# A graph network of four layers: layer two's table as pairs of 64-row products, a written-out count of edges, and rectification and factor in one operation

## The chip, the cores and the metric

The kernel runs on one core of a Trainium2 chip. That core has a matrix engine (TensorE, PE in the rows; its weight loads are PEld), a vector engine (VectorE, DVE), a scalar engine (ScalarE, ACT), a general engine (GpSimd, POOL), a synchronising engine that issues transfers (SyncE, SP) and 16 DMA engines between the on-chip memory (SBUF) and the main memory (HBM). TensorE writes to an accumulation memory (PSUM) of eight banks, each 128 partitions by 512 float32. The metric is the device time of one execution in microseconds.

## The reference

3,125 nodes have 64 features each; 103,125 edges, sorted by target node, carry a type out of 16, a type out of 8 and a weight. Four layers run one after the other on the node array `x`, each on a normalised and rectified copy of it:

```python
h = jnp.maximum(_layernorm(x, axis=-1), 0.0)
x = x + _L0_gnn_ref(h, src, dst, edge_type_8, edge_weight1, ...)   # layer one
...
x = x + _L1_gnn_ref(h, L1_gnn_weight, edge_weight1, src, dst, edge_type_16)   # layer two
...
# inside layer two:
transformed = jnp.einsum('nd,rdo->nro', h, weight)    # 3125 x 16 x 64
msg = transformed[src, rel_type] * norm
agg = jax.ops.segment_sum(msg, dst, num_segments=n_nodes)
return jax.nn.relu(agg)
```

Layer one is the same with 8 types, a bias and a self loop. Layer three sums neighbours' rows with degree factors, and layer four is an attention over the edges. `_layernorm(x)` is `(x - m) / sqrt(v + eps)`, so the rectified copy is max(x - m, 0) times a positive factor as well as max of the product.

## The kernel before, in words

Nodes stand in 25 windows of 128 (`NW = 25`). The 103,125 edges are packed into 832 tiles of up to 128 edges of one target window (`T = 832`), which are worked off in 52 groups of 16. Every engine has its own program, written out by hand, and engines wait for each other by semaphores; nothing is reordered by a scheduler.

**Start.** DVE clears some tiles (`w1_sb[D:P]` among them, L1470), normalises layer one's input (`norm_dve`), and turns the edge lists into records. It then counts how many of each partition's 806 edges fall into each of the windows: a loop of 4 turns with 7 comparisons each (L1511 to L1520), where the window number comes from a tile `buckets` that each turn copies from `iota`. Beside it PE multiplies layer one's table in 25 windows and ACT copies it out of PSUM (`take_table`, L803). When both the table's last copy and the count are done, PE sums the counts over the partitions (L1428, L1429). From them DVE works out where each tile starts; then SP loads the records of each group (L427), and POOL starts to gather.

**An edge pass (layers one and two).** POOL gathers, for each tile, 128 rows of the layer's table from HBM (L560), one indirect DMA a tile. DVE builds one-hot matrices (L853, L858, L862) and multiplies the gathered rows by the edge weights (L865), PE multiplies one-hot matrices to count pairs of windows for layer three (L628) and to sum the messages into the accumulators `acc` (L637), and ACT empties the pair counts (L509, L514).

**Between the passes.** `update_dve` adds `acc` to `xs`, `norm_dve` normalises: after the reciprocal deviation in `stat[:, 2, :]`, L771 multiplies the centred copy `cs` by it into `hs`, and L773 takes the maximum with 0 (for layer four L776 does it twice, into the two halves of `twice`). PE clears the four banks of `acc` (L583), turns `hs` window by window (L568, 25 products of a 128 x 64 block with the identity) and DVE copies the turned rows to `hT` (L787): feature i of a node stands on partition i, partitions 64 to 127 hold a bias row of ones (partition 64) and zeros. POOL writes those two before its second pass (L1414, L1416, semaphore `s_last_row`). Then `node_pe` multiplies the table: for each window two products over all 128 partitions into two of the four banks of `work` (L600), `w1_sb` being the right side with its lower half zero. DVE copies the even windows out (L801) and ACT the odd ones (L803), 1,024 columns each; SP stores each to HBM in order of windows (`store_table`, L391, 512 KB), out of four buffers in turn (`piece`). A buffer is written again when the store of four windows ago has landed (`lay.stored`). POOL gathers when all 25 stores have landed.

The weights of layer two come by SP's queue behind the records of layer one (`late_weights`, L440). After the table `edge_pe` waits for the last copies, fills the four banks of `work` with zeros (L613), and tells DVE by `lay.tile` that it may write one-hot matrices.

## Time and profile before

| | us |
|---|---|
| median of 3 runs | 3935.39 (3931.87 to 3936.98) |
| the profiled execution | 3935.72 |
| its span, first to last instruction | 3933.9 |
| PE busy, span's share | 3131.6, 80% |
| POOL busy | 2539.5, 65% |
| DVE busy | 2377.9, 60% |
| ACT busy | 518.5, 13% |

The profiled execution lies 1.8 us above its span, which is what stands before the first and behind the last instruction. In the span, layer one's edge pass runs from about 90 to 1202 us, layer two's from 1272 to 2401 us, layer three from there to 2608 us, and layer four to the end. The times of the rows further down count from the span's start. In a timeline a row is: start, length, engine, line, operation, what it writes and reads, how many in a row, and in brackets how long the engine had been idle before it and what ended that.

### The profile page before, as it was taken

The page shows a single profiled execution, that of the slowest core. Times are in us where ns is not written, and L with a number is a line of the kernel's source. Part 1 is how long each engine was busy: PE and PEld are TensorE (multiplying, and loading weights), DVE is VectorE, ACT ScalarE, POOL GpSimd, SP SyncE. Part 2 cuts the span into 40 slices and gives each one's busy share as a digit, 9 for nine tenths or more (in the row PEclk, how much of TensorE's full clock was granted, in tenths as well). Part 3 has the DMA queues.
Part 4 walks back from the last instruction along what each step waited for, and adds up shares of the span by engine and source line. Part 5 has one row for each costly group of instructions (what it writes and reads, how often), then busy time and mean ns, then how long its engine had stood idle before and what let it go on. Part 6 is the DMA issues. An engine that isn't in the chain of part 4 may idle for free.

```text
span 3933.9 us, 91440 instructions
## 1 busy us (share of the span) xinstructions
PE 3131.6 (80%) x31308; PEld 2820.4 (72%) x31309; DVE 2377.9 (60%) x4418; ACT 518.5 (13%) x1848; POOL 2539.5 (65%) x2530
## 2 busy tenths in 40 slices
PE   4888888888887778888888776878888888888883
PEld 2788888878884778777878775345777777777772
DVE  7777777777774677767777774234444444444434
ACT  2111122112112111111211111001000000000000
POOL 1777777777771777777777772004777777777741
PEclk8898988988898888988888887887555555555555
DMA  4222232111124111111111116524222222222220
GB/s 122 46 46 45 46 54 49 43 42 51 43 42 146 42 41 41 41 40 44 45 40 41 41 41 182 202 98 171 75 77 71 76 77 71 75 77 71 75 37 22
DMA packets 246952, 264.16 MB, mean 67 GB/s; under 512 B 175552, under 2 KB 176448, under 8 KB 246640
## 3 DMA queue, kind: packets, MB, share of 16 engines
q0 software_dynamic: 80688, 112.24, 13.8%
q1 hardware_dynamic: 154182, 109.13, 9.0%
q10 hardware_dynamic: 12026, 42.13, 2.8%
q8 instruction: 25, 0.41, 0.0%
q14 instruction: 31, 0.25, 0.0%
HBM read 185.50 MB, written 77.77 MB: 67 GB/s over the span
## 4 chain that ended last, share of the span: by engine, by line
POOL 49%; issue 22%; PE 10%; SPq 10%; DVE 5%; DMA 2%; ACT 1%; POOLq 0%; DVEq 0%; ACTq 0%
POOL kvT L560 29%; POOL scratch L1242 20%; SPq L427 8%; PE acc L664 3%; SPq L423 1%; PE work L1008 1%; PE work L600 1%; PE work L1020 1%; PE acc L637 1%; PE work L628 1%; DMA kvT<-table,stage_row 1%; DMA scratch<-counts 1%; DVE scratch L858 0%; DVE scratch L1517 0%; DVE scratch L1033 0%
## 5 line engine op out<-in xcount | busy, mean ns | idle before, releaser
L560 POOL DMA_INDIRECT kvT<-table,stage_row x1664 | 1681.7, 1011 | 617.3 <-issue 527.9
L628 PE MATMUL work<-scratch 128*128 128x128 bf16 x20800 | 1349.5, 231 | 253.0 <-ACT work L514 159.4
L628 PEld LDWEIGHTS work<-scratch 128*128 128x128 bf16 x20800 | 1310.1, 104 | 290.9 <-issue 289.8
L1242 POOL DMA_INDIRECT scratch<-table,stage_row x832 | 831.3, 999 | 576.1 <-DMA table<-evac 308.2
L858 DVE TENSOR_SCALAR scratch<-iotas,stage_f 128x1664 bf16<-128x1664 f16 x1664 | 1038.7, 684 | 228.8 <-PE work L628 211.5
L637 PE MATMUL acc<-kvT,scratch 128*128 128x65 f32 x3328 | 503.3, 322 | 154.9 <-DVE kvT L865 132.8
L637 PEld LDWEIGHTS acc<-kvT,scratch 128*128 128x128 f32 x3328 | 487.6, 237 | 172.5 <-issue 172.5
L1195 PE MATMUL acc<-kvT,scratch 128*128 128x68 f32 x1664 | 368.7, 423 | 70.7 <-issue 70.7
L1195 PEld LDWEIGHTS acc<-kvT,scratch 128*128 128x128 f32 x1664 | 358.9, 332 | 80.0 <-issue 80.0
L1164 PE MATMUL work<-q_parts,scratch 128*128 x2496 | 323.6, 232 | 75.8 <-issue 72.2
L1164 PEld LDWEIGHTS work<-q_parts,scratch 128*128 128x128 bf16 x2496 | 259.7, 104 | 148.8 <-issue 92.0
L509 ACT ACTIVATE digits<-work 128x512 f32<-128x512 f32 (+1 forms) x175 | 83.0, 555 | 1825.3 <-PE work L628 1825.3
L865 DVE TENSOR_TENSOR kvT<-kvT,early 128x1024 f32<-128x1024 f32 x104 | 127.2, 1223 | 297.3 <-DMA kvT<-table,stage_row 296.9
L853 DVE TENSOR_TENSOR scratch<-iotab,local 128x512 bf16<-128x512 bf16 x416 | 284.5, 684 | 20.7 <-DVE stage_f L846 15.5
L1110 DVE TENSOR_TENSOR kvT<-scratch,work 128x1024 f32<-128x1024 f32 x52 | 63.5, 1220 | 331.2 <-DMA scratch<-table,stage_row 331.2
L862 DVE CAST scratch<-scratch 128x512 f32<-128x512 bf16 x416 | 212.6, 511 | 0.0
L523 ACT ACTIVATE junk<-digits 128x128 bf16<-128x128 f32 x625 | 192.6, 308 | 18.1
L1202 PEld LDWEIGHTS work<-mark,kvT 128*68 128x68 f32 x1664 | 194.8, 233 | 0.0
L1202 PE MATMUL work<-mark,kvT 128*68 128x2 f32 x1664 | 193.8, 251 | 0.0
L1128 DVE TENSOR_TENSOR kvT<-scratch,kvT 128x1024 f32<-128x1024 f32 x52 | 63.7, 1225 | 158.5 <-ACT kvT L1221 158.5
L664 PE MATMUL acc<-scratch,recs 128*128 128x512 f32 (+1 forms) x350 | 141.9, 567 | 3.3 <-DMA scratch<-counts 3.3
L1097 DVE TENSOR_TENSOR scratch<-iota,masked 128x512 f32<-128x512 f32 x208 | 130.4, 688 | 7.6
(246 smaller groups left out, 1434.3 us busy)
## 6 DMA issues: line engine op xcount, KB each, us to landing
kvT<-table,stage_row POOLq DMA_INDIRECT x1664
scratch<-locals_t SPq DMA_DIRECT2D x52, 512.0 KB
counts<-digits ACTq DMA_DIRECT2D x25, 832.0 KB
scratch<-counts SPq DMA_DIRECT2D x25, 832.0 KB, 7.8
counts<-digits ACTq DMA_DIRECT2D x25, 768.0 KB
scratch<-counts SPq DMA_DIRECT2D x25, 768.0 KB, 7.1
recs<-records SPq DMA_DIRECT2D x832, 2.0 KB
table<-evac SPq DMA_DIRECT2D x26, 512.0 KB, 2.6
```

The lines of the kernel that those rows point to most:

```text
L427: sp.dma_start(recs[:, bass.ds(g.n * G + k, 1), :].rearrange("p o r -> p (o r)"), records[bass.ds(starts[k], P), :]).then_inc(s_recs[g.hal ...
L560: pool.indirect_dma_start(ring[:, h, j, 0:D], None, table, bass.IndirectOffsetOnAxis(stage_row[h][:, j:j + 1], 0)).then_inc(lay.gathered[h ...
L628: last = nc.tensor.matmul(bank(s // 4)[:, s % 4 * P:(s % 4 + 1) * P], wide[(h * G + j) % WIDE][:, s * P:(s + 1) * P], hotb[h][:, j, :], st ...
L637: last = nc.tensor.matmul(acc[:, bass.ds(offs_[j], DW)], hot[h][:, j, :], ring[:, h, j, :], start=False, stop=False, skip_group_check=True)
L664: last = nc.tensor.matmul(acc[:, g % 4 * BANK:g % 4 * BANK + many * P], twin(i * SW + j), block_in[i][:, 0:many, j * P:(j + 1) * P], start ...
L853: nc.vector.tensor_tensor(hotb[g.half][:, few, :], iotab[:, :].unsqueeze(1).broadcast_to([P, WB, P]), local[:, bass.ds(g.n * G + b * WB, W ...
L858: last = nc.vector.tensor_scalar(wide[(g.half * G + j) % WIDE], iotas[:, :], stage_f[g.half][:, 0, j:j + 1], None, ALU.is_equal)
L862: nc.vector.tensor_copy(hot[g.half][:, few, :], hotb[g.half][:, few, :])
L1164: last = nc.tensor.matmul(work[:, BANK + j * D:BANK + (j + 1) * D], hotT[:, j, :], q_parts[:, i, bass.ds(offsets[j], D)], start=(i == 0), ...
L1195: nc.tensor.matmul(acc[:, bass.ds(offsets[j], AW)], inner[g.half][:, j, :], msg[g.half][:, j, :], start=False, stop=False, skip_group_chec ...
L1202: last = nc.tensor.matmul(bank(3)[0:AW, 2 * j:2 * j + 2], msg[g.half][:, j, :], mark[g.half][:, j, :], start=True, stop=True)
L1242: pool.indirect_dma_start(rows3[h][:, j, :], None, table3, bass.IndirectOffsetOnAxis(stage_row[h][:, j:j + 1], 0)).then_inc(lay.gathered[h ...
```

## The change

Layer two's table is made in pairs of windows. PE turns two windows at a time, 13 products instead of 25 (`turn_pairs_pe`), so that in `hT` an even window stands on partitions 0 to 63 and the odd one beside it on 64 to 127. `w1_sb` holds the weights twice, once in each half (two loads of 256 KB instead of one). `pairs_pe` multiplies 64 rows at a time: for each of two column halves, the even window's 64 rows and then the odd one's. The results go to the four banks of `work` for even pairs and to the four of `acc` for odd ones. `acc` is therefore cleared behind the table, in `edge_pe`. The clearing of `w1_sb[D:P]`, the two memsets on POOL and `s_last_row` go away.

The count is written out: 26 comparisons with the window's number as a constant, no loop and no `buckets`.

`norm_dve` writes max(cs, 0) times the factor in one operation; for layer four twice, straight into `twice`.

```diff
@@ late_weights
-            sp.dma_start(w1_sb[0:D, :, :], w1.rearrange("r i o -> i r o")).then_inc(s_weights3, 16)
+            for i in range(2):
+                sp.dma_start(w1_sb[i * D:(i + 1) * D, :, :], w1.rearrange("r i o -> i r o")).then_inc(s_weights3, 16)
@@ node_pe
-            for b in range(ACC_BANKS):
-                last = nc.tensor.matmul(acc[:, b * BANK:(b + 1) * BANK], identb[:, :], zeros[:, :], start=True, stop=False, skip_group_check=True)
+            if k == 0:
+                clear_acc()
             pe.wait_ge(lay.norm, 1)
-            turn_pe(pe, lay.turned, lay.turned_sb, D, lambda w: hs[:, w, :])
...
+                turn_pairs_pe(pe, lay)
...
-                pe.wait_ge(s_last_row, 2)
+            if k == 1:
+                pairs_pe(pe, lay)
+                return
...
+        def turn_pairs_pe(pe, lay):
+
+            for p in range(SW):
+                n = min(2, NW - 2 * p) * D
+                if p % 4 == 0 and p >= 8:
+                    pe.wait_ge(lay.turned_sb, p // 4 - 1)
+                last = nc.tensor.transpose(bank((p // 4) % 2)[0:n, (p % 4) * P:(p % 4 + 1) * P], hs[:, 2 * p:min(2 * p + 2, NW), :].rearrange("p w d -> p (w d)"), ident[:, :])
+                if p % 4 == 3 or p == SW - 1:
+                    last.then_inc(lay.turned, 1)
+
+        def made(p, i):
+
+            both = (work, acc)[p % 2]
+            return both[:, i * 2 * BANK:(i + 1) * 2 * BANK]
+
+        def pairs_pe(pe, lay):
+
+            pe.wait_ge(lay.turned_sb, -(-SW // 4))
+            for p in range(SW):
+                many = min(2, NW - 2 * p)
+                for i in range(many):
+                    if p >= 2:
+                        pe.wait_ge(lay.taken[i], p - 1)
+                for c in range(2):
+                    for i in range(many):
+                        rows = slice(i * D, (i + 1) * D)
+                        last = nc.tensor.matmul(made(p, i)[:, c * BANK:(c + 1) * BANK], hT[rows, p * P:(p + 1) * P], w1_sb[rows, c * 8:(c + 1) * 8, :].rearrange("i r o -> i (r o)"), start=True, stop=True)
+                        if c == 1:
+                            last.then_inc(lay.made, 1)
@@ edge_pe
+            if k == 1:
+                clear_acc()
@@ norm_dve
-            after(nc.vector.tensor_tensor(hs[:, :, :], cs[:, :, :], wide(stat[:, 2, :]), ALU.mult))
-            if k < 3:
-                after(nc.vector.tensor_scalar(hs[:, :, :], hs[:, :, :], 0.0, None, ALU.max))
-            else:
-                for i in range(2):
-                    after(nc.vector.tensor_scalar(twice[:, :, i * D:(i + 1) * D], hs[:, :, :], 0.0, None, ALU.max))
+            for i in range(1 if k < 3 else 2):
+                o = hs[:, :, :] if k < 3 else twice[:, :, i * D:(i + 1) * D]
+                after(nc.vector.scalar_tensor_tensor(o, cs[:, :, :], 0.0, wide(stat[:, 2, :]), ALU.max, ALU.mult))
@@ take_table
-                engine.wait_ge(lay.made, w + 1)
+                engine.wait_ge(lay.made, min(w - w % 2 + 2, NW) if lay is L[1] else w + 1)
@@ POOL's program
-            pool.wait_ge(L[0].done, 1)
-            pool.memset(hT[D:P, :], 0.0).then_inc(s_last_row, 1)
-            pool.wait_ge(s_last_row, 1)
-            pool.memset(hT[D:D + 1, :], 1.0).then_inc(s_last_row, 1)
@@ DVE's program
-            dve.memset(w1_sb[D:P, :, :], 0.0).then_inc(s_dve, 1)
...
-            with dve.Fori(0, CB // 7) as i:
-                steps.enter(i, 8)
-                after(nc.vector.tensor_copy(buckets[:, :], iota[:, bass.ds(i * 7, 7)]))
-                for j in range(7):
-
-                    steps.wait(but=min(j, 3))
-                    steps.then(nc.vector.tensor_scalar((isb, cum, picked, pos)[j % 4], win, buckets[:, j:j + 1], None, ALU.is_equal, ALU.add,
-                                                       accum_out=totals[:, bass.ds(i * 7 + j, 1)]))
...
+            for w in range(NB):
+                if w >= 4:
+                    steps.wait(but=3)
+                steps.then(nc.vector.tensor_scalar((isb, cum, picked, pos)[w % 4], win, float(w), None, ALU.is_equal, ALU.add, accum_out=totals[:, w:w + 1]))
```

What stands in a row on TensorE's queue between the first edge pass and the second, in the kernel before (a row is: line, operation, what it writes and reads, size, how many in a row; `kvT` is the tile that `hT` names, `w_sb` the weights):

```order
L644 MATMUL acc<-zeros,identb 128x1 x4
L583 MATMUL acc<-zeros,identb 128x512 x4
L568 MATMUL work<-ident,hs 64x128 x25
L600 MATMUL work<-w_sb,kvT 128x512 x50
L613 MATMUL work<-zeros,identb 128x512 x4
```

The same place in the changed kernel; the two middle rows come five times more before the last one with x2:

```order
L683 MATMUL acc<-zeros,identb 128x1 x4
L618 MATMUL work<-ident,hs 128x128 x12
L618 MATMUL work<-ident,hs 64x128
L638 MATMUL work<-w_sb,kvT 128x512 x4
L638 MATMUL acc<-w_sb,kvT 128x512 x4
...
L638 MATMUL work<-w_sb,kvT 128x512 x2
L610 MATMUL acc<-zeros,identb 128x512 x4
L652 MATMUL work<-zeros,identb 128x512 x4
```

The four products that clear `acc` have moved from before the turning to behind the table; the 50 products are still 50, and change between `work` and `acc` every four.

VectorE's queue at the count in the kernel before (the loop's body stands once; three more comparisons like the last follow in it):

```order
L1508 COPY scratch<-scratch 128x806
L1511 UNCONDITIONAL_BRANCH
L1511 ISA
L1513 COPY buckets<-iota 128x7
L87 ISA
L1517 REGISTER_ALU
L1517 TENSOR_SCALAR scratch,totals<-scratch,buckets 128x806
L1517 ISA
```

And in the changed kernel:

```order
L1540 COPY scratch<-scratch 128x806
L1546 TENSOR_SCALAR scratch,totals<-scratch 128x806 x26
L1550 CAST falls_i<-work 1x1
L1552 COPY small<-work 26x1
L1553 TENSOR_SCALAR small_i<-small 26x1
```

The branch, the copy of the window numbers and the register work between the comparisons are gone.

## Rows read from the trace of the kernel before

**Rows 1.** The page's chain that ended last: shares of the span by line.
```profile
POOL kvT L560 29%; POOL scratch L1242 20%; SPq L427 8%; PE acc L664 3%; SPq L423 1%; PE work L1008 1%; PE work L600 1%; PE work L1020 1%; PE acc L637 1%; PE work L628 1%; DMA kvT<-table,stage_row 1%; DMA scratch<-counts 1%; DVE scratch L858 0%; DVE scratch L1517 0%; DVE scratch L1033 0%
```

**Rows 2.** Timeline of the start, VectorE up to the count.
```profile
2.36 0.91 DVE L1470 MEMSET w_sb<- 64x1024 f32 x1 [0.16 <-issue]
...
24.33 0.99 DVE L773 TENSOR_SCALAR hs<-hs 128x1600 f32<-128x1600 f32 x1
...
32.41 0.90 DVE L1508 COPY scratch<-scratch 128x806 int32<-128x806 int32 x1
```

**Rows 3.** Timeline of the count's end: ACT's last table copy, last comparisons, the sum.
```profile
59.02 0.60 ACT L803 ACTIVATE evac<-work 128x512 f32<-128x512 f32 x1 [0.48 <-PE work L600]
...
62.33 1.05 DVE L1517 TENSOR_SCALAR_CACHE_REDUCE scratch<-scratch,buckets 128x806 f32<-128x806 f32 x1
...
63.30 1.05 DVE L1517 TENSOR_SCALAR_CACHE_REDUCE scratch<-scratch,buckets 128x806 f32<-128x806 f32 x1
...
64.72 0.19 PE L1428 MATMUL work<-ones,falls 128*1 128x1 f32 x2 [5.57 <-DVEq L1521]
```

**Rows 4.** Timeline between the passes: normalising, turning, first table product.
```profile
1215.19 1.83 DVE L771 TENSOR_TENSOR hs<-cs,stat 128x1600 f32<-128x1600 f32 x1
1217.05 0.99 DVE L773 TENSOR_SCALAR hs<-hs 128x1600 f32<-128x1600 f32 x1
...
1218.16 4.31 PE L568 MATMUL work<-ident,hs 128*64 128x128 f32 x20 [10.70 <-DVEq L778]
...
1224.36 43.15 PE L600 MATMUL work<-w_sb,kvT 128*128 128x512 f32 x100 [0.79 <-DVE kvT L787]
```

**Rows 5.** Timeline: the table's first and last copy and store, and the first gather.
```profile
1226.35 1.23 DVE L801 COPY evac<-work 128x1024 f32<-128x1024 f32 x1 [2.14 <-PE work L600]
...
1227.60 1.85 SPq L391 DMA_DIRECT2D table<-evac  x2
...
1268.80 0.32 SPq L391 DMA_DIRECT2D table<-evac  x1
1268.83 1.04 PE L613 MATMUL work<-zeros,identb 128*128 128x512 bf16 x4 [1.32 <-DVE evac L801]
...
1272.33 1.87 POOL L560 DMA_INDIRECT kvT<-table,stage_row  x1 [63.66 <-DMA table<-evac]
```

**Rows 6.** Groups by line, 1224 to 1273 us: busy us, mean ns of one, idle before.
```profile
L600 PE MATMUL work<-w_sb,kvT 128*128 128x512 f32 x100 | 43.2, 593 | 0.8 <-DVE kvT L787 0.8
```

**Rows 7.** DMA issues, 1224 to 1275 us: count, KB each, us to landing.
```profile
table<-evac SPq DMA_DIRECT2D x13, 512.0 KB, 2.6
```

**Rows 8.** Stretches: length, busy us of PE, PEld, DVE, ACT, POOL, clock, DMA share, GB/s.
```profile
1228.30:1229.80 1.50, 1.50 (x5) 0.75 (x4) 0.02 (x1) 0.79 (x1) 0.00 (x0) 1.00 0.86 350
...
2412.00:2416.00 4.00, 0.00 (x0) 0.00 (x0) 3.49 (x5) 0.22 (x1) 0.00 (x0) 0.50 1.02 408
...
1280.00:1287.00 7.00, 5.68 (x96) 5.39 (x96) 3.72 (x7) 0.00 (x0) 5.47 (x6) 1.00 0.16 32
...
2760.00:2780.00 20.00, 13.98 (x86) 12.29 (x86) 9.11 (x18) 0.72 (x3) 15.43 (x16) 0.50 0.26 77
```

**Rows 9.** Timeline of layer four's turning of 128-wide blocks.
```profile
2625.91 0.68 DVE L1030 COPY scratch<-work 128x512 f32<-128x512 f32 x1
...
2626.65 1.11 PE L568 MATMUL work<-ident,scratch 128*128 128x128 f32 x4 [0.93 <-DVE scratch L1030]
```

**Rows 10.** Timeline: VectorE's first multiplication by edge weights in layer two's pass.
```profile
1295.20 1.22 DVE L865 TENSOR_TENSOR kvT<-kvT,early 128x1024 f32<-128x1024 f32 x1 [11.48 <-DMA kvT<-table,stage_row]
```

**Rows 11.** Timeline of layers three and four: an operation of the new form, the norm, TensorE's start.
```profile
2402.07 0.61 DVE L888 SCALAR_TENSOR_TENSOR xs<-acc,xs 128x448 f32<-128x448 f32 x1
...
2415.25 0.99 DVE L773 TENSOR_SCALAR hs<-hs 128x1600 f32<-128x1600 f32 x1
...
2423.03 1.96 PE L977 MATMUL work<-attT 64*64 64x64 f32 x16 [17.19 <-DVE attT L982]
...
2618.85 3.67 DVE L776 TENSOR_SCALAR scratch<-hs 128x1600 f32<-128x1600 f32 x2
```

More of the change, by code:

```diff
@@ L374, in gnn_kernel @@
         s_block = [sem(f"s_block{i}") for i in range(len(block_in))]
-        s_last_row = sem("s_last_row")
         s_hsTp, s_hsT = sem("s_hsTp"), sem("s_hsT")
@@ L598, in node_pe, with clear_acc @@
                 lhsT = hT[:, w * P:(w + 1) * P]
-                for c in range(R * D // BANK):
-                    last = nc.tensor.matmul(bank((w % 2) * 2 + c), lhsT, wts[:, c * 8:(c + 1) * 8, :].rearrange("i r o -> i (r o)"), start=True, stop=True)
+                for c in range(R0 * D // BANK):
+                    last = nc.tensor.matmul(bank((w % 2) * 2 + c), lhsT, w0_sb[:, c * 8:(c + 1) * 8, :].rearrange("i r o -> i (r o)"), start=True, stop=True)
                 last.then_inc(lay.made, 1)
-                if k == 0:
-                    nc.tensor.matmul(acc[:, acc_at(w):acc_at(w) + D], lhsT, loop_sb[:, :], start=False, stop=False, skip_group_check=True)
+                nc.tensor.matmul(acc[:, acc_at(w):acc_at(w) + D], lhsT, loop_sb[:, :], start=False, stop=False, skip_group_check=True)
+        def clear_acc():
+            for b in range(ACC_BANKS):
+                nc.tensor.matmul(acc[:, b * BANK:(b + 1) * BANK], identb[:, :], zeros[:, :], start=True, stop=False, skip_group_check=True)
+        def turn_pairs_pe(pe, lay):
[22 more added lines that the diff above has]
+                            last.then_inc(lay.made, 1)
         def edge_pe(pe, k):
@@ L783, in table_dve @@
                 return
-            for g in range(-(-NW // 4)):
-                n = min(4, NW - 4 * g) * P
+            for g in range(-(-SW // 4)):
+                n = min(4, SW - 4 * g) * P
+                rows = P if 8 * g + 8 <= NW else D
                 dve.wait_ge(lay.turned, g + 1)
-                nc.vector.tensor_copy(hT[0:D, g * 4 * P:g * 4 * P + n], bank(g % 2)[0:D, 0:n]).then_inc(lay.turned_sb, 1)
+                nc.vector.tensor_copy(hT[0:rows, g * 4 * P:g * 4 * P + n], bank(g % 2)[0:rows, 0:n]).then_inc(lay.turned_sb, 1)
             take_table(dve, lay, 0, (R0, R1)[k] * D)
@@ L798, in take_table @@
                 o = piece(w, width)
-                i = work[:, w % 2 * 2 * BANK:w % 2 * 2 * BANK + width]
+                i = made(w // 2 if lay is L[1] else 0, w % 2)[:, 0:width]
                 if parity == 0:
@@ L968, in rel3_pe @@
         def rel3_pe(pe):
-            pe.wait_ge(s_weights3, 16 * (W3 + 3))
+            pe.wait_ge(s_weights3, 16 * (W3 + 4))
             pe.wait_ge(L[1].taken[1], NW // 2)
@@ L1473, in _ @@
             dve.sem_inc(s_clear, 1)
-            dve.wait_ge(s_dve, 11)
+            dve.wait_ge(s_dve, 10)
             dve.sem_inc(s_clear, 1)
             dve.memset(hT[D:D + 1, :], 1.0).then_inc(s_dve, 1)
-            dve.wait_ge(s_dve, 12)
-            steps.done = 12
+            dve.wait_ge(s_dve, 11)
+            steps.done = 11
             after = steps.after
@@ L1508, in _ @@
             after(nc.vector.tensor_copy(recs_in[:, :, 3], raw_dst))
-            with dve.Fori(0, CB // 7) as i:
-                steps.enter(i, 8)
-                after(nc.vector.tensor_copy(buckets[:, :], iota[:, bass.ds(i * 7, 7)]))
-                for j in range(7):
-                    steps.wait(but=min(j, 3))
-                    steps.then(nc.vector.tensor_scalar((isb, cum, picked, pos)[j % 4], win, buckets[:, j:j + 1], None, ALU.is_equal, ALU.add,
-                                                       accum_out=totals[:, bass.ds(i * 7 + j, 1)]))
-                steps.wait()
-                steps.leave(CB // 7)
+            for w in range(NB):
+                if w >= 4:
+                    steps.wait(but=3)
+                steps.then(nc.vector.tensor_scalar((isb, cum, picked, pos)[w % 4], win, float(w), None, ALU.is_equal, ALU.add, accum_out=totals[:, w:w + 1]))
+            steps.wait()
             dve.sem_inc(s_sizes, 1)
```

7 lines of the change are left out of this document (4 added, 3 removed).

## The prediction

> **What bounds the kernel now.** I read the page's chain that ended last first. Half of it is POOL issuing gathers, the 29% of the edge passes and the 20% of layer four [rows 1]. The change touches none of these instructions. So what can be won lies where POOL waits for something: at the start and in the hand-over from layer one to layer two, and, with DVE and PE alone, in the norms of layers three and four. The chain says little of these (1% for L600, 0% for L1517), since they are short; I therefore read four stretches of the timeline. At the start DVE works without a pause from the clears to the last comparison, and PE begins the sum of counts 0.37 us behind it [rows 2, 3]. Between the passes DVE normalises, PE turns, and then PE works for 43.15 us without a gap on the table, while each copy and store is done well before the next product is; POOL has been idle for 63.66 us when the last store lands [rows 4, 5]. There PE is the bound, not the transfers. In layers three and four the norm stands between the previous layer's end and PE's first product.
>
> **The start.** The clear of the weights' lower half, 0.91 us, goes, and nothing beside DVE is late at that point: 0.91. The maximum, 0.99 us, goes into the multiplication [rows 2]. I take the combined operation at the price of the plain product over the same 1,600 columns, 1.83 [rows 4]; an operation of the new form takes 0.61 for 448 columns [rows 11], and the two join to 1.06 ns a column and 0.14 us fixed, which leaves no room for a dearer form. With the gap of 0.04 between two operations the saving is 1.03. Both together: everything up to the count is 1.94 earlier.
>
> The count: comparisons start 0.97 us apart (62.33, 63.30), each 1.05 long [rows 3]. Before, they begin behind the copy that ends at 32.41 + 0.90 = 33.31 [rows 2] and end at 63.30 + 1.05 = 64.35, which is 28 comparisons and four turns of loop work. After, 26 of them begin at 31.41 and end at 31.41 + 25 x 0.97 + 1.05 = 56.7. But PE also waits for the last copy of layer one's table, which ends at 59.02 + 0.60 = 59.62 [rows 3]; it follows the norm, so 1.94 earlier, 57.68. That is now the later of the two by 1 us. PE starts the sum 0.37 behind what releases it: 58.05 instead of 64.72. **The start gives 6.7.** Had the copy not been there, it would be 7.6; a count without any gain at all would leave 1.9. The later steps (starts of tiles, records, first gather) only follow from that sum, so I let all of it pass.
>
> **Between the passes.** The norm again gives 1.03 [rows 4]. The turning takes 1224.36 - 1218.16 = 6.2 us for 25 blocks of 64 columns with seven copies. After, there are 13 blocks in four groups. Layer four turns blocks of the same width: four in 1.11, copied in 0.68 [rows 4, 9]. PE does the first two groups in 2.1; the third needs the first group's copy (1.8) and ends at 3.2, its copy at 3.9, the last short copy at 4.1, and PE goes on at 4.3. **1.9 less**, between 1.3 (if copies and products do not overlap as neatly) and 2.7 (if the clock is at its upper level for all of it).
>
> The table itself, from the first product to the first gather, takes 1272.33 - 1224.36 = 47.97 us before [rows 4, 5]. The new products have the same columns, so each costs between what it costs now and half of it. Now a record is 43.15 / 100 = 0.43 [rows 4], a pair of windows has eight of them, 3.45 us. If the two halves of the array work beside each other all the time, it is 1.73. No row of this trace shows two products at once, so I keep both ends. Which of them is true matters only up to the next bound. DVE's copy of 1.23 [rows 5] for a pair isn't it, nor ACT's. The stores are: 25 of 512 KB, 13.1 MB. At 1228.3 to 1229.8 they run at 350 GB/s with the DMA engines busy for 0.86 of the time, which makes 407 if they were busy throughout; reads of the same kind in layer three reach 408 in a stretch with full queues [rows 8]. I take 390, a little under both, since here four buffers and SP's order have to keep the queue full: 33.6 us, 2.69 a pair. A pair of products has to take less than that, which needs only a fifth of the work to overlap. The chain is then: first pair made, 2.0 (1226.35 - 1224.36, the same four record times); copy, 1.25; one store's time to landing without its bytes, 2.6 - 1.3 = 1.3 [rows 7]; the bytes, 33.6; POOL behind the last landing, 1272.33 - (1268.80 + 2.6) = 0.9 [rows 5, 7]. Sum 39.05, **8.9 less**. At 408 GB/s it is 10.4 less, at the 350 of the row 5.1 less. The four buffers suffice: a buffer's own round is 1.25 + 2.6 = 3.85 us, and four stores at 1.34 take 5.4.
>
> The Trainium skill ("TensorE: Matmul & The Clock Gate", Part 3: Packing small matmuls) says that products whose operands start on different partition groups run at the same time, while they still start and end in program order; by that rule a pair of windows would come to the lower end above, and stores would bind. The same notes ("DMA: Bandwidth & Descriptors", Specifications) give about 358 GB/s as a core's limit to HBM; by that the bytes would take 36.6 us and the whole kernel 3 us more than I forecast. The trace's 408 over 4 us speaks against that limit for reads; no row shows a full queue of writes.
>
> What moves behind the table: clearing `acc` stands between the last copy and the release of DVE's one-hots, 1.04 us on PE if it costs what the same four products cost for `work` [rows 5], twice that at the lower clock. Its cover is the first group's gather: DVE later sits idle for 11.48 us until its 16 gathers have landed [rows 10], and the last store's landing now trails the last copy by more than before. I cost it at nothing; without cover it would be 2. The second load of weights, one transfer of 256 KB on SP's queue, stands behind the records, where nothing waits for SP before the table's first store. POOL's two memsets weren't waited for.
>
> **Layers three and four.** In layer three the maximum of 0.99 stands before the row scaling on DVE, whose next copy releases PE after 17.19 us of idling [rows 11]: 1.03. The block loads that PE needs afterwards are bound to PE's own progress, so this should pass; at worst it is 0. In layer four two passes of 3.67 together follow the product; now two combined ones of the same price, and the product goes: 1.87.
>
> **The sum** against the profiled execution: 3935.7 - 6.7 - 1.0 - 1.9 - 8.9 - 1.0 - 1.9 = 3914.3. The median of the runs is 0.3 lower than that execution: **3914**. By the bounds of the terms alone the forecast's own range is 3912 (408 GB/s and a quick turning) to 3919 (350 GB/s, nothing in layer three).
>
> **Rivals.** *The halves don't overlap, or the clock falls.* Then a pair keeps 3.45 us, PE stays the bound and the table's 8.9 is 0; the forecast is 3923. For it: no row shows two products at once. The clock would do the same: with PE waiting a good third of the time it could drop to its lower level, 1.2 GHz, where even overlapping products take 3.45 a pair. Against: in a stretch of the edge pass with PE busy for 5.68 of 7 us the granted clock is 1.00; in layer four it is 0.50 with PE busy for 13.98 of 20 us at that slower rate, which is half as much work [rows 8]. The paced table lies between them, nearer to the first. Chance 0.20 for the two.
>
> *Part of the gains is off the path.* The start may lose its lead to the records' transfer or the table's stores, or the block loads take layer three's microsecond: 3919 to 3922 with the table as forecast. For it: 6.7 us go through several hand-overs that I have not costed one by one. Against: no wait on a transfer ends last up to the sum. Chance 0.10.
>
> *Slower: 64-row products can't be queued behind each other.* A record is busy for 593 ns on average though the next starts after 430 [rows 6], so 160 ns of each are its way through the array, hidden by the next; a weight load is 0.75 / 4 = 0.19 us, hidden too [rows 8]. If every record on the other half waits for the array to empty and then for its load, the table's 100 records cost 0.35 us more each, 35 us, instead of winning 8.9: 3923 + 35 = 3958. Equal to before it would be at 0.125 us a record ((3935.7 - 3923.2) / 100), and slower by more than 0.2% from 0.2 on. For it: no row shows a 64-row product of this size, and before this change all of them fill 128 rows. Against: nothing but its novelty. Chance 0.03. The skill ("TensorEngine Tiling", Key Properties) has such a drain for a change of the tiling mode, not for a change of the tile within it; by that rule there would be two in the whole table, under 1 us.
>
> **How the numbers follow.** Forecast 0.67 (3912 to 3919), the gains lost in part 0.10, no overlap 0.20 (3921 to 3925), drain 0.03. The range reaches down to 3910 for terms that I took on the low side and up to 3924. A measurement of this kernel can tell about 0.2%, 8 us, from no change; 3927.5 is the limit. Every case but the drain lies below it, some of the no-overlap case's upper end near it. Faster 0.93, within 0.04, slower 0.03.
>
> **What would show it.** In the profile after: the count's 26 comparisons 0.97 apart without gaps, and PE's sum released by ACT's copy at about 58. Products starting in pairs, with PE idle between pairs for the table's later part and waiting for DVE's or ACT's copy, these in turn waiting for stores; 37 us between the first product and the last landing, DMA share near 1 in it, clock 1.00. DVE still idle before its first multiplication by weights, though `acc` is cleared later. If PE has no gap in the table, the halves don't overlap; if its clock reads 0.50, it was that; if DVE never waits for a store, 390 GB/s was wrong. I would be wrong in the start if DVE or SP then waits for a transfer where it didn't.

## The result, and the profile after

The changed kernel takes 3908.6 us in the median of 4 executions (3901.6 to 3914.5), the kernel before 3934.2 beside it: ratio 0.9934, 95% interval 0.9916 to 0.9952. That is faster, as forecast, but by 25.5 us instead of 21.4, and 1.4 us below the forecast range's low end. The profiled execution is the quickest of the four (3901.6); where one trace can mislead, a second profile of each kernel, taken later, stands beside it.

| stretch, us | before, two profiles | after, two profiles | forecast |
|---|---|---|---|
| span's start to the sum of counts | 64.72, 64.73 | 58.24, 56.78 | -6.7 |
| sum of counts to layer one's first gather | 25.52, 25.51 | 23.64, 24.58 | 0 |
| layer one's gathers up to the norm | 1115.4, 1113.0 | 1109.0, 1114.8 | 0 |
| layer two's norm to the first turning | 12.55, 12.56 | 10.55, 10.55 | -1.03 |
| turning to the first table product | 6.20, 6.20 | 4.05, 4.05 | -1.9 |
| table to the first gather | 47.97, 47.97 | 39.69, 39.69 | -8.9 |
| layer two's gathers up to layer three's norm | 1132.5, 1132.2 | 1134.0, 1133.4 | 0 |
| layer three | 203.7, 200.8 | 200.1, 199.8 | -1.03 |
| layer four's norm to its first gather | 86.85, 86.76 | 84.32, 84.33 | -1.87 |
| the rest | 1238.6, 1238.5 | 1236.3, 1234.4 | 0 |

The chain that ended last is still led by the gathers, at nearly the shares of [rows 1]:

```profile
POOL kvT L560 28%; POOL scratch L1279 21%; SPq L426 9%; PE acc L703 3%; PE work L667 2%; PE acc L676 2%; SPq L422 1%; PE work L1045 1%; DMA table<-evac 1%; DMA kvT<-table,stage_row 1%; DMA scratch<-counts 1%; PE work L1057 1%; PE work L603 0%; DVE scratch L895 0%; DVE scratch L1070 0%
```

**The start.** Timeline of after (start, length, engine, line, operation, how many, and the idle time before it with what ended it): the norm's first operation, a table copy, the last comparison, the table's last copy and the sum's weight load. These answer to [rows 2, 3].

```profile
13.60 1.82 DVE L801 TENSOR_REDUCE stat<-xs 128x25 f32<-128x1600 f32 x1 [0.86 <-DMA xs<-in_x_dram]
...
54.64 1.26 ACT L840 ACTIVATE evac<-work 128x512 f32<-128x512 f32 x2 [1.14 <-DMA table<-evac]
...
54.82 0.98 DVE L1546 TENSOR_SCALAR_CACHE_REDUCE scratch<-scratch 128x806 f32<-128x806 f32 x1
...
57.59 0.60 ACT L840 ACTIVATE evac<-work 128x512 f32<-128x512 f32 x1 [0.48 <-PE work L603]
58.24 0.09 PEld L1461 LDWEIGHTS work<-ones,falls 128*1 128x1 f32 x2 [0.66 <-ACT evac L840]
```

The count ends at 55.8, and the sum is released by ACT's copy, as the prediction has it. One wait on a transfer is new, which the prediction had named as a sign against it: the norm waits 0.86 us for `x` (the clear that was dropped had covered that). That a table copy waits 1.14 us for a store is not new; in the kernel before it is 1.03:

```profile
53.90 1.23 ACT L803 ACTIVATE evac<-work 128x512 f32<-128x512 f32 x2 [1.03 <-DMA table<-evac]
```

In the second profile of the changed kernel neither wait is there: the norm begins at 12.88, and the sum at 56.78.

**Between the passes.** Timeline of after: the one-operation norm, turning, first products, first copy and first stores; it answers to [rows 4] and the first of [rows 5].

```profile
1199.35 1.82 DVE L812 SCALAR_TENSOR_TENSOR hs<-cs,stat 128x1600 f32<-128x1600 f32 x1
...
1201.38 3.20 PE L618 MATMUL work<-ident,hs 128*128 128x128 f32 x13 [13.11 <-DVEq L814]
...
1205.43 3.78 PE L638 MATMUL work<-w_sb,kvT 64*128 64x512 f32 x8 [0.85 <-DVE kvT L824]
...
1209.25 1.23 DVE L838 COPY evac<-work 128x1024 f32<-128x1024 f32 x1 [3.97 <-PE work L638]
...
1210.51 0.82 SPq L390 DMA_DIRECT2D table<-evac  x2
```

The table's middle, one pair:

```profile
1226.07 1.99 PE L638 MATMUL work<-w_sb,kvT 64*128 64x512 f32 x8 [0.59 <-ACT evac L840]
1226.22 1.23 DVE L838 COPY cs<-acc 128x1024 f32<-128x1024 f32 x1 [1.39 <-DMA table<-cs]
...
1227.51 1.02 ACT L840 ACTIVATE scratch<-acc 128x1024 f32<-128x1024 f32 x1 [1.58 <-DMA table<-scratch]
```

Eight records take 1.99 us, where eight one after the other would take 3.45 [rows 4]: the halves overlap. PE waits for a copy, and each copy waits for a store. The stretches (length, busy us of PE, PEld, DVE, ACT, POOL with counts, granted clock, DMA share, GB/s) show the rest, to be held against the first of [rows 8]:

```profile
1205.40:1209.00 3.60, 3.57 (x9) 1.66 (x11) 0.00 (x0) 0.00 (x0) 0.00 (x0) 0.50 0.02 5
1209.00:1211.00 2.00, 2.00 (x10) 0.95 (x8) 1.23 (x1) 1.02 (x1) 0.00 (x0) 0.80 0.00 0
...
1215.00:1236.00 21.00, 16.07 (x65) 6.57 (x66) 9.80 (x8) 8.51 (x9) 0.00 (x0) 1.00 1.02 405
```

For 21 us the transfers run at 405 GB/s with the engines full, but the first pair was made at a clock of 0.50 (1.2 GHz) and took 3.78 us. The issues of the stretch, against [rows 7], show a store landing after 3.8 us where it was 2.6:

```profile
table<-evac SPq DMA_DIRECT2D x13, 512.0 KB, 3.8
```

The table's end in after: last copy, last store, clearing of `acc`, DVE's first one-hots, first gather (last three of [rows 5]), and DVE's first multiplication by weights [rows 10]:

```profile
1239.11 1.23 DVE L838 COPY evac<-work 128x1024 f32<-128x1024 f32 x1 [1.34 <-DMA table<-evac]
...
1240.36 0.32 SPq L390 DMA_DIRECT2D table<-evac  x1
...
1240.39 1.79 PE L610 MATMUL acc<-zeros,identb 128*128 128x512 bf16 x4 [2.89 <-DVE evac L838]
...
1244.04 2.44 DVE L895 TENSOR_SCALAR scratch<-iotas,stage_f 128x1664 bf16<-128x1664 f16 x4 [2.30 <-PE work L652]
...
1245.12 0.96 POOL L560 DMA_INDIRECT kvT<-table,stage_row  x1 [71.35 <-DMA table<-evac]
...
1289.44 1.23 DVE L902 TENSOR_TENSOR kvT<-kvT,early 128x1024 f32<-128x1024 f32 x1 [3.07 <-DMA kvT<-table,stage_row]
```

DVE's one-hots wait 2.30 us for PE's clears, yet DVE is idle again before the weights, 3.07 us against 11.48 [rows 10]. The clearing is covered, with less to spare.

### The profile page after: what moved, and what is told of

It is laid out like the page before. It is cut to its first block, busy times and chain, and to the rows that moved or that the text cites. A ratio compares the mean times of both kernels' runs of the same rounds, so it can differ in the third digit from the quotient of the medians.

```text
span 3899.8 us, 91320 instructions
## 1 busy us (share of the span) xinstructions
PE 3093.7 (79%) x31296; PEld 2796.4 (72%) x31297; DVE 2365.6 (61%) x4402; ACT 518.6 (13%) x1848; POOL 2529.5 (65%) x2528
## 4 chain that ended last, share of the span: by engine, by line
POOL 49%; issue 22%; PE 11%; SPq 10%; DVE 4%; DMA 3%; ACT 1%; POOLq 0%; ACTq 0%; DVEq 0%
POOL kvT L560 28%; POOL scratch L1279 21%; SPq L426 9%; PE acc L703 3%; PE work L667 2%; PE acc L676 2%; SPq L422 1%; PE work L1045 1%; DMA table<-evac 1%; DMA kvT<-table,stage_row 1%; DMA scratch<-counts 1%; PE work L1057 1%; PE work L603 0%; DVE scratch L895 0%; DVE scratch L1070 0%
```

## The experiments

Ratios are to executions of the kernel before on the same chip, with 95% intervals. Where there is none, the kernel was executed once, and the argument goes by its trace. The diffs shown are the part of each edit that matters.

### The three parts, each alone, and the whole again

One part of the diff applied to the kernel before at a time: the count (L1511 to L1520), the norm (L771 to L776), and everything else (the table in pairs, without the two). Beside them the changed kernel again.

> The changed kernel once more, to see which stretches of its trace repeat. Theory (the gain lies in the stretches between the edge passes): start to first gather 81.9 us, layer one's norm to the turning 10.5, turning 4.05, first table product to first gather 39.7, layer three 200 to 203, and the two edge passes together within 5 us of the 2248 of before, on either side. Median about 26 us below before. Rival (the passes themselves became shorter, 6 us in the first one): the first pass again near 1109 us and the median 32 to 34 us below before.

> The kernel before with the count written out and nothing else. Theory: the sum of counts is now released by ACT's last table copy (59.6), so it starts at about 60.1 instead of 64.7; and as TensorE has then paused for half a microsecond instead of 5.6 its clock stays at the upper level for the products behind the sum, which gives 1.8 more up to the first gather (90.2 before, 83.9 then). In all 6.3 us less. Rival (the clock has nothing to do with it): sum to first gather stays 25.5 and the whole is 4.6 less.

> The kernel before with rectification and factor in one operation and nothing else. Theory: each norm is 1.03 shorter, layer four's 1.87, all on the path: 5.0 us less; layer one's norm to the turning 11.5 instead of 12.55. Rival (the norm of layer two in the changed kernel gained 2.0 because of this edit): 10.55 there and 6 us less in all. Second rival (layer three's gain of 3.6 us comes from this edit): layer three at 200 instead of 203.7.

> The kernel before with the table in pairs and nothing else of the change (the count's loop and the two-step norm are back). Theory: norm to turning 11.5 (1.05 less than before, since POOL's two clears no longer run beside VectorE's small operations), turning 4.05, first product to first gather 39.7, the start 0.4 to 0.9 less: 11.9 to 12.5 us less in all. Rival (POOL's clears cost nothing): norm to turning 12.55 and 11 less. Rival (halves overlap only because the norm came earlier): the table 48.

| | median us | ratio to before (3932.4) | saved | forecast's steps for it |
|---|---|---|---|---|
| whole again | 3906.3 | 0.9932 [0.9919, 0.9946] | 26.0 | 21.4 |
| count alone | 3924.8 | 0.9981 [0.9971, 0.9990] | 7.6 | 4.7 |
| norm alone | 3925.3 | 0.9980 [0.9970, 0.9989] | 7.1 | 5.0 |
| table alone | 3919.6 | 0.9970 [0.9959, 0.9980] | 12.8 | 11.7 |

The parts add up to 27.4, against 26.0 for the whole; with intervals of about 4 us to either side of each, no part is seen to hide another. Each is a little above what the steps give, within its interval. The last column is worked out as in the prediction: with the count alone the copy at 59.62 becomes the last (64.72 - 59.99 = 4.7); the norm alone has 1.03 three times and 1.87; the table alone 0.91 + 1.9 + 8.9. In the trace of the count alone the sum starts at 59.76, and the gather follows after 25.3 us, where a shortening to 23.7 had been expected: the clock falls about 61.6, before these products (62.8) as in the kernel before. In the changed kernel it falls at 62.9 and two of four groups of them still ran at 1.00, hence its 23.64. A group of two products of the kernel before at 0.50, and one of the changed kernel at 1.00:

```profile
69.40 1.59 PE L1439 MATMUL work<-geq,small 25*128 25x416 f32 x2
```

```profile
62.07 0.86 PE L1472 MATMUL work<-geq,small 25*128 25x416 f32 x2
```

The table alone took 40.69 us from the first product to the first gather, where 39.7 had been expected. One of its stores came late. ACT's copies in the middle of the table wait about 1.6 us for theirs, and this one 3.42:

```profile
1235.80 1.02 ACT L843 ACTIVATE scratch<-acc 128x1024 f32<-128x1024 f32 x1 [3.42 <-DMA table<-scratch]
```

Two kernels further down have one such wait each (3.43 and 3.44 us), and their tables take 40.71 and 41.16 us. The two profiles of the changed kernel have none. So 39.69 is the table without a late store, and three traces of the five that have this table unchanged took 1.0 to 1.5 us more. What holds the store up isn't known.

### POOL's two memsets back, into memory nobody reads

```diff
@@ POOL's program (the changed kernel)
             gather_rows(pool, 0)
+            pool.wait_ge(L[0].done, 1)
+            pool.memset(scratch[D:P, 0:NP], 0.0).then_inc(s_idle, 1)
+            pool.wait_ge(s_idle, 1)
+            pool.memset(scratch[D:D + 1, 0:NP], 1.0).then_inc(s_idle, 1)
             gather_rows(pool, 1)
```

> The changed kernel with POOL's two clears put back at their old place (64 x 3200 and 1 x 3200 float32 into a tile that nobody reads), so that they run beside VectorE's norm of layer two. Theory (a clear on POOL holds up VectorE's small operation): the second operation of the norm takes 1.2 us instead of 0.18, waiting for the end of the second clear, and norm to turning is 11.5 instead of 10.55. Rival (nothing but coincidence): it stays at 0.18 and 10.55.

Layer two's norm to the first turning takes 11.62 us instead of 10.55. The kernel before, in the timeline of POOL and DVE:

```profile
1205.91 2.76 POOL L1416 MEMSET kvT<- 1x3200 f32 x1
...
1207.46 1.25 DVE L763 TENSOR_SCALAR stat<-stat 128x25 f32<-128x25 f32 x1
```

This kernel, with the memsets elsewhere in memory:

```profile
1197.02 2.76 POOL L1453 MEMSET scratch<- 1x3200 f32 x1
1198.56 1.25 DVE L802 TENSOR_SCALAR stat<-stat 128x25 f32<-128x25 f32 x1
```

The changed kernel:

```profile
1192.68 0.18 DVE L802 TENSOR_SCALAR stat<-stat 128x25 f32<-128x25 f32 x1
```

An operation over 25 columns takes 1.25 us instead of 0.18 and ends 0.04 and 0.03 us behind POOL's memset (1205.91 + 2.76 = 1208.67; 1207.46 + 1.25 = 1208.71; here 1199.78 and 1199.81). It works on other data and waits for no semaphore of POOL (the kernel of this experiment has DVE wait for the memsets only later, before its second edge pass). The reduction over 1,600 columns ahead of it runs beside the memset at its usual 1.82. So the memset itself holds the small operation up, in whichever of the two tiles it writes, and that was 1.07 us on the path. The norm alone (memsets kept) and the table alone (memsets gone, norm in two operations) come to 11.53 and 11.57 us, half-way each. The Trainium skill ("SBUF — State Buffer", Who interferes with whom) says that VectorE and GpSimd share a pair of ports that one instruction holds until it ends, and that VectorE's `tensor_scalar` can need that pair while an operation with one input outside the two-port modes doesn't; the two rows agree, the reduction with the second half of it. That the ports are the reason is the page's account; the runs show only the delay. The kernel as a whole: 3911.3.

The table took 40.71 us here, with a late store. Behind it PE had waited 2.47 us, and about 1 us later its clock fell, in the middle of the table, and was back at 1.00 by 1237:

```profile
1233.00:1234.00 1.00, 1.00 (x7) 0.28 (x4) 0.62 (x1) 0.39 (x1) 0.00 (x0) 0.74 0.99 406
1234.00:1235.00 1.00, 1.00 (x6) 0.25 (x4) 0.00 (x0) 0.63 (x1) 0.00 (x0) 0.50 0.88 352
```

In the trace of the table alone PE waited as long (2.46 us), the clock stayed at 1.00, and the table took 40.69. So the late store costs the microsecond, and the fall of the clock nothing that is seen.

### All products on the lower 64 rows

The windows are turned one by one as before, and every product reads rows 0 to 63; the order, banks, copies and stores are those of the changed kernel.

```diff
@@ pairs_pe
-                        rows = slice(i * D, (i + 1) * D)
+                        rows = slice(0, D)
```

> The changed kernel with every product on the lower 64 rows: windows are turned one by one as before, eight banks and the order of products stay as in the change. Theory (what makes it fast is that the two windows of a pair stand on different halves): the products don't overlap, 0.43 us each of 100, first product to last one 43 us, first product to first gather 47 to 48, turning 6.2. Rival (64 rows instead of 128 or the eight banks alone make it fast): 39.7. Rival (a 64-row product costs more than a 128-row one): above 50.

Timeline of PE, the first pair, and the stretch behind it:

```profile
1217.99 3.67 PE L638 MATMUL work<-w_sb,kvT 64*128 64x512 f32 x8 [0.59 <-DVE kvT L824]
```

```profile
1222.00:1258.00 36.00, 36.00 (x86) 15.66 (x85) 13.17 (x11) 10.96 (x11) 0.00 (x0) 1.00 0.73 291
```

From the first to the last product it is 42.56 us (before 42.6, changed 31.5), PE without a gap, transfers at 0.73. The table takes 48.87, turning 6.21. The last store is issued 44.4 us behind the first product, as in the kernel before; the gather follows it after 4.43 us instead of 3.53, which is the 0.9 us above 47.97. So a 64-row product costs no more and no less than one of 128 rows; the two halves beside each other are the table's whole gain, and the rival "no overlap" is what this kernel is: 3928.6.

### Half of each table row stored

The output lacks half of each table row of layer two (those columns are zeros), so layer two's result is another; the copies stay whole.

```diff
@@ store_table
-                sp.dma_start(rows[w], piece(w, width))
+                n = width // 2 if lay is L[1] else width
+                sp.dma_start(rows[w][:, 0:n], piece(w, width)[:, 0:n])
```

> The changed kernel with only the first half of every row of layer two's table stored (256 KB a window; the other half is filled with zeros during the first edge pass, so the result is not the reference's). Theory (the stores bind the table at 405 GB/s): first product to first gather falls from 39.7 to about 29, where TensorE's 1.9 us a pair is the next bound. Rival (TensorE or the copies already bind): it stays above 36.

The table falls from 39.69 to 31.95 us, PE nearly without gaps (18.21 of 20 us), the engines not full:

```profile
1216.00:1236.00 20.00, 18.21 (x81) 8.09 (x78) 12.23 (x11) 10.04 (x10) 0.00 (x0) 1.00 0.69 261
```

The stores bind in the changed kernel, and the next bound, PE with the copies, lies 7.7 us lower. The 29 that was expected left too little for the head of the table, 5.1 us up to the first store. The whole kernel took 3901.8.

### PE kept busy while it waits for the norm

```diff
@@ node_pe, before pe.wait_ge(lay.norm, 1), and likewise in layer three's start
+            for _ in range((6, 6, 8)[k]):
+                clear_acc()
```

> The changed kernel with products that only clear the accumulators once more, while TensorE would stand idle before the turning: 24 of them in layers one, two and four, 32 in layer three. Theory (the table's first pair and the turning run at the lower clock because TensorE comes out of idleness; 1.2 instead of 2.4 GHz): the granted clock is 1.00 from the turning on, turning to table 3.2 instead of 4.05, first product to first gather 37.8 instead of 39.7, layer three about 1 less, layer one's start 1 less, in all 4 to 6 us less than the changed kernel. Rival (the clock falls anyway, or the extra products delay the real ones): no difference or a loss.

3906.6, ratio 0.9923 [0.9910, 0.9937]: not to be told from the changed kernel's 0.9932. Stretches in layer two: the clears, turning with the first product, the products after that.

```profile
1205.00:1211.50 6.50, 3.77 (x22) 1.91 (x20) 5.24 (x6) 0.22 (x1) 0.00 (x0) 0.99 0.00 0
1212.00:1218.50 6.50, 5.54 (x15) 2.90 (x17) 1.92 (x5) 0.38 (x1) 0.00 (x0) 0.50 0.00 0
1219.00:1225.00 6.00, 5.04 (x24) 2.17 (x22) 3.06 (x4) 2.19 (x3) 0.00 (x0) 1.00 0.81 325
```

The clock is up while PE only clears. It falls 1.2 us behind the first turned block, for which PE had waited idle for 2.73 us, and stays down for 4.4 us of the table, as in the changed kernel. Turning became 3.62, 0.4 less. The table took 41.16 us, but not because of the clock: up to 26 us behind the first product its copies begin as in the changed kernel, to 0.2 us, and then one waits 3.44 us for a late store. The warm-up's place was wrong; that a better one helps isn't shown by it.

### The kernel before once more

> The kernel before, once more, as a second profile of it: the first profile had its last stretch (from layer four's first gather to the end) at 1238.6 us and layer three at 203.7 us, while eight other kernels' last stretch, which none of them changes, took 1233.6 to 1236.5 us. Theory: both stretches of the first profile are its own scatter; then the last stretch is near 1235 here and layer three near 202. Rival: they belong to the kernel, and the change wins there something that none of its terms names; then 1238 and 203.7 come again. The hand-over must not move: norm to turning 12.55, turning 6.2, table 47.97 us.

Median 3935.1, ratio 1.0005 [0.9995, 1.0015]. All hand-overs repeat to 0.1 us. Layer three took 200.80 instead of 203.66, so most of the 3.6 us that two traces seemed to show there was scatter of the first: over all traces this layer took 199.8 to 203.6 us with the new norm and 200.8 to 203.9 without it. The last stretch gave 1238.5 again, but the next three kernels on that chip, all with the change, gave 1239.0, 1238.9 and 1239.2: it doesn't go with the change.

### The first pair in halves, and the last window's store

The first two windows are copied and stored in two halves of 512 columns.

> The changed kernel, with the table's first pair of windows copied and stored in two halves of 512 columns each, so that the first store can go out after four product records instead of eight. Theory: from the second store on the table is bound by the bytes, and what stands before the first store (pair 3.8 us at the lower clock, copy 1.2 us) is on the path in full; the first store leaves about 1.9 + 0.6 = 2.5 us earlier, and the table falls from 39.7 to 37.2 us. Rival: the stores' own rate isn't what ends the table (PE, the copies or SP's issuing do), and it stays above 39 us.

The first store goes out 2.79 us after the first product instead of 5.08, but the table takes 39.49, 0.2 less. Stretches of it:

```profile
1219.00:1220.00 1.00, 1.00 (x6) 0.42 (x5) 0.10 (x1) 0.10 (x1) 0.00 (x0) 1.00 0.97 367
1220.00:1221.00 1.00, 1.00 (x8) 0.41 (x4) 1.00 (x1) 0.92 (x1) 0.00 (x0) 1.00 0.42 158
1221.00:1222.00 1.00, 1.00 (x8) 0.59 (x6) 0.51 (x2) 0.39 (x1) 0.00 (x0) 1.00 0.07 29
1222.00:1223.00 1.00, 1.00 (x6) 0.33 (x5) 0.84 (x1) 0.64 (x1) 0.00 (x0) 1.00 1.01 401
```

The DMA engines run dry for over a microsecond: the second pair too was made in part at the lower clock (1.5 of its 2.6 us) and came too late. The time is the rival's and so is the reason, PE, but only at the head and at the lower clock: what stands before full transfers is two pairs of products, not one.

Next, with the halves kept, the last window's store cut to its 53 nodes (the other 75 rows are filled with zeros during layer one's pass):

```diff
@@ store_table
-                sp.dma_start(rows[w][:, a:width], piece(w, width)[:, a:width])
+                n = N - w * P if lay is L[1] and w == NW - 1 else P
+                sp.dma_start(rows[w][0:n, a:width], piece(w, width)[0:n, a:width])
```

> As the one before, and the store of the table's last window cut to its 53 real nodes (the other 75 rows are filled with zeros during layer one's pass), 0.3 of 13.1 MB less. If the bytes bind at 405 GB/s: 0.76 us less again, the table at 36.5 us, and the whole kernel about 3.3 us faster than the changed one, ratio to the kernel before near 0.9925. If something else ends the last window (its copy and the time of a store to land), the bytes left out give nothing and the table stays at 37.2 us; if neither edit helps, the ratio is that of the changed kernel, 0.993.

3922.2, ratio 0.9963 [0.9949, 0.9976]: **slower than the changed kernel**, against both theories. The table takes 45.21 us. The end of it, by issue, by stretch and in POOL's timeline:

```profile
table<-evac SPq DMA_DIRECT2D x1, 212.0 KB
```

```profile
1250.00:1259.50 9.50, 6.74 (x78) 6.77 (x79) 7.89 (x16) 0.81 (x4) 0.00 (x0) 0.59 0.07 24
```

```profile
1259.82 1.13 POOL L568 DMA_INDIRECT kvT<-table,stage_row  x1 [77.51 <-DMA table<-evac]
```

The last store, issued at 1246.88, carries 212 KB, and POOL can begin 12.9 us later; meanwhile the core moves 24 GB/s with a DMA share of 0.07, about 1 engine of 16. The Trainium skill ("DMA: Bandwidth & Descriptors", Why a DMA increments its semaphore by 16 and not by 1) says that a transfer issued from SP is split over the largest number of engines up to 16 that divides the slowest dimension of both its sides, which is one for 53. So one size was changed, 53 rows to 64:

> The kernel of e11_short with one size changed: the last window's store has 64 rows instead of 53 (256 KB instead of 212 KB, and of 512 KB in the changed kernel). In e11_short the core moved 24 GB/s over the 9.5 us behind the last full store, as if one DMA engine of 16 carried the 53 rows alone, and the table took 45.2 us. Theory: 53 rows can't be dealt out to 16 engines and 64 can; the end is then bound by bytes as in e10_head, 0.26 MB less at 405 GB/s, and the table takes 38.9 us (39.5 in e10_head), the whole kernel about 0.8 us less than the changed one, ratio near 0.993. Rival: any store of fewer than 128 rows goes slowly; then 45 us or, with one engine for 256 KB, 47, and a ratio of 0.996 again.

3913.1, ratio 0.9930 [0.9917, 0.9944], the changed kernel's again. The table takes 36.83 us, the shortest of all, and the last store lands in time:

```profile
1209.43 1.99 PE L646 MATMUL work<-w_sb,kvT 64*128 64x512 f32 x8 [0.85 <-DVE kvT L834]
...
1211.33 0.83 SPq L393 DMA_DIRECT2D table<-evac  x2
...
1246.26 1.15 POOL L568 DMA_INDIRECT kvT<-table,stage_row  x1 [68.86 <-DMA table<-evac]
```

The rule on the 53 rows stands. The 2.7 us against the 39.49 of the whole store, though, aren't the 0.26 MB: from the last store's issue to the gather it is 4.57 us instead of 4.75. Whole stores took 4.5 to 4.8 us there over six traces, so nothing of the expected 0.65 is seen, and why is open. The rest goes with the clock. In this execution and in the one of the 53 rows it rose about 1 us before the first product, and the last copy began 31.0 us behind that product in both; in the one with whole stores it rose 5 us behind it, and the last copy began at 33.5.

## Why the prediction was right or wrong

**Right, with their sizes.** Turning 1.9 less (2.15). The overlap of the halves, the stores as the new bound, copies waiting for them, no loss by clearing `acc`. The one-operation form at the product's price (1.82 and 1.83). Layer three: from the norm to PE's first product 18.22 before [rows 11] and 17.18 after, 1.04 for the forecast 1.03. Layer four: 14.26 and 12.40, 1.86 for 1.87. Its stretch gained another 0.6 behind that. This goes with the norm's edit, for the norm alone has it (84.18 us) and the count and the table alone don't (86.62 each); how isn't shown.

**Right in kind, near in size by luck.** The sum of counts was to start at 58.05, released by ACT's copy, and started at 58.24 and 56.78. The first is near because the new wait for `x` and the wait for a store were both there; without them the second is 1.3 us earlier than forecast. The comparisons came 0.91 us apart and not 0.97, which changes nothing while the copy ends later.

**Wrong in the step.** "POOL's two memsets weren't waited for" looked at semaphores alone. The memset at 1205.91 held VectorE's small operation at 1207.46 for 1.07 us, on the path, and the trace of before showed it: an operation of 25 columns at 1.25 us. The term for layer two's norm should have been 1.03 + 1.07 = 2.1; it measured 2.0. Of the errors that made the kernel faster than forecast this is the one whose cause an experiment shows.

**Right in sum, wrong in its terms.** The table was to take 39.05 us and takes 39.69. The first pair was put at 2.0 and took 3.8, since it ran at a clock of 0.50: before, the rise fell into the turning, at about 1221.7, 3.5 us behind its first product; now it comes at 1209.8, 8.4 us behind it, and the work has already passed on to the table. The transfers were put at 390 GB/s and ran at 405, which gives back 33.6 - 32.4 = 1.2. Why the rise comes later is open: it stood 3.3 to 4.3 us behind the first turned block in the five traces that turn one window at a time, and with pairs 2.9 and 3.1 us behind it in two traces and 7.6 to 9.4 in seven. The clock rival was set aside on the strength of the paced middle, rightly (1.00 there, but for the fall behind a late store, which cost nothing that is seen); it decides at the head instead. The store rate was right only for a table in which no store comes late. Of the pages weighed in the prediction, the Trainium skill's "TensorE: Matmul & The Clock Gate" (Part 3: Packing small matmuls) is borne out by the pairs of 1.99 us. The limit of about 358 GB/s in the Trainium skill's "DMA: Bandwidth & Descriptors" (Specifications) is not: 405 GB/s for 21 us, and the measurement decides.

**Left at nothing.** Behind the sum of counts the changed kernel gained 1.9 and 0.9 us, because small products begin before the clock falls. By how much differs from trace to trace: the count alone gained 0.2, and the stretch took 23.6 to 25.3 us over all traces with the changed start.

**The tally.** By the table's rows the stretches with a named cause give, as the mean of the two profiles: 7.2 at the start, 1.4 behind it, 2.0, 2.15, 8.3, and 2.5 in layer four; with layer three's 1.0 that is 24.6, where the forecast had 21.4. Term by term the kernel gained more than forecast by 1.0 at the memsets, 1.4 behind the sum of counts, 0.5 before it, 0.6 in layer four and 0.25 in the turning, and less by 0.6 in the table. (The 8.3 is the table without a late store; with one it was 6.8 to 7.3.) The medians' 25.5 and 26.0 leave about 1 us, which is less than the passes differ from run to run (layer one's 1109 to 1119 us over all profiles). The miss of the range follows from the same: its low end, 3910, allowed for 4 us below the sum's terms, and unknown gains had been looked for only in the terms named, not in what the removed instructions did to their neighbours. By the first measurement alone the forecast is not excluded (0.9952 of 3934 is 3915); the repeat's interval, 0.9919 to 0.9946, ends at the forecast's own ratio, 0.9946.

## What to carry to other kernels

When an instruction is removed, look in the trace not only for who waits on it, but for operations of other engines that are longer beside it than elsewhere: 25 columns at 1.25 us instead of 0.18 was there to be seen. Where a stage is handed from one bound to another, cost its first items by what the clock is when they begin: here the first pair took 3.8 us and not 2.0. Look at a row count before cutting a transfer to save bytes: with 53 rows the table took 8.4 us more than with 64. And where stores bind, read several traces before taking one as the stage's length.

## What the runs showed of the hardware

- Stores from SBUF to HBM ran at 405 GB/s for 21 us, as fast as the reads of [rows 8], at 3.8 us from issue to landing with three or four under way. In three of eight traces with this table and full rows one store came late, and a copy waited 3.4 us for it instead of 1.6.
- float32 products on the two 64-row halves overlap: eight records of 512 columns in 1.9 to 2.0 us, against 3.45 for eight on one half or on all 128 rows. A pair takes 3.8 us at a clock of 0.50.
- The clock's rise came between 1.2 us before and 5.4 us behind the table's first product, over the nine traces with the table in pairs over two halves. It isn't a matter of this work alone. With the first pair in halves the last copy began 2.5 us earlier in the two traces with the early rise than in the one with the late.
- A memset on GpSimd (2.76 us, one partition) held a `tensor_scalar` of VectorE over 25 columns until it ended, 1.25 us instead of 0.18, and did not slow a reduction over 1,600 columns.
- A comparison with accumulation takes 0.98 us with a constant and starts every 0.91; with the number from memory 1.05 and 0.97 [rows 3].
